# Later weight loads placed between attention steps, with one wait for each at its first use

## What was changed

The six groups of later loads leave the end of the first part and are put into the list at the start of steps 12, 18, 40, 48, 54 and 62, the constants as the fourth instead of the first. TensorE's program waits for a weight's semaphore at the first group that uses it and not again; before, every group waited for it.

```diff
-REST = [("cst",), ("wv", 2), ("wq", 2), ("w8",), ("wv", 3), ("wq", 3)]
+REST = {12: ("wv", 2), 18: ("wq", 2), 40: ("w8",), 48: ("cst",), 54: ("wv", 3), 62: ("wq", 3)}
...
         if last:
             add(("ev",) + last)
-        for e in REST:
-            add(e)
...
         for n, (c, h, s) in enumerate(its):
             st["n"] = n
+            if n in REST:
+                seq.append(REST[n])
             finish(("q", c, h // 2))
...
+        here = set()
+
+        def weights_here(name, landed):
+            if name not in here:
+                here.add(name)
+                t.wait_ge(landed, 16)
...
-                    t.wait_ge(s_wv[P], 16)
+                    weights_here(("v", P), s_wv[P])
...
-                    t.wait_ge(s_wq[P], 16)
+                    weights_here(("q", P), s_wq[P])
```

## The program it belongs to

```python
xn = _layernorm(x, axis=-1)
s = attention(xn, qkv_weights)         # 16 heads of 64, causal mask, softmax
...
amax = jnp.max(jnp.abs(xn), axis=-1, keepdims=True)
x_scale = jnp.maximum(amax, EPS) / 127.0
x_q = jnp.clip(jnp.round(xn / x_scale), -128, 127).astype(jnp.int8)
f = (x_q @ weight_q.T) * x_scale * weight_scale[None, :] + bias
...
x = x + s * silu(f)
```

## Where the time went without the edit

| what | value |
|---|---|
| time, median of 3 | 648.14 us |
| the profiled execution's own time | 648.41 us |
| its span, slowest core | 646.9 us |
| TensorE matmul busy | 588.6 us (91%) |
| ScalarE busy | 571.7 us (88%) |
| VectorE busy | 337.6 us (52%) |
| GpSimd busy | 173.9 us (27%) |
| traffic of GpSimd's DMA queue (q0) | 3.67 MB, 3.8% of 16 engines' span |

### Profiler output for the unedited kernel

The page is one execution under the profiler, slowest core; times in us unless marked ns, Lnnn a source line. Parts: engine busy times, 40 slices in busy tenths (PEclk is TensorE's granted clock), DMA queues, the critical chain, the costliest instruction groups (busy, mean ns, idle before and its releaser), DMA issues.

```text
span 646.9 us, 21606 instructions; the slowest of 8 cores (639.5 to 646.9 us)
## 1 busy us (share of the span) xinstructions
PE 588.6 (91%) x8264; PEld 356.6 (55%) x8264; DVE 337.6 (52%) x667; ACT 571.7 (88%) x678; POOL 173.9 (27%) x214
## 2 busy tenths in 40 slices
PE   2899997999999999999998999999999998988874
PEld 1799885566656566555544555545455443444443
DVE  3798740323323324557678767767666545553110
ACT  2587654899999999999999999999999997999995
POOL 2454450000000002112163343535333343141110
PEclk9999999999999999999999999999999998999998
DMA  8889936110110131643696779769767565612320
GB/s 240 274 232 266 241 47 128 29 48 24 38 42 22 40 80 37 148 109 91 147 213 162 179 178 197 200 155 203 172 149 171 149 180 116 140 40 61 92 58 17
DMA packets 110948, 82.70 MB, mean 128 GB/s; under 512 B 38016, under 2 KB 100480, under 8 KB 110848
## 3 DMA queue, kind: packets, MB, share of 16 engines
q1 hardware_dynamic: 108352, 77.61, 47.9%
q0 software_dynamic: 2352, 3.67, 3.8%
q10 hardware_dynamic: 144, 0.03, 0.0%
HBM read 55.61 MB, written 14.68 MB: 109 GB/s over the span
## 4 chain that ended last, share of the span: by engine, by line
PE 69%; ACT 9%; issue 8%; DVE 8%; DMA 3%; POOL 1%; SPq 1%; DVEq 0%; ACTq 0%; POOLq 0%
PE sT L1021 18%; PE O L1054 17%; PE sT L945 9%; ACT eT L902 8%; PE pm L912 7%; PE pm L994 7%; PE pm L916 7%; DMA w8s<-wk 2%; DVE amx L791 2%; PE O L931 1%; DVE on L859 1%; DMA xqT<-xqb 1%; DVE z L818 1%; PE pm L931 1%; DVE xnT L825 1%
## 5 line engine op out<-in xcount | busy, mean ns | idle before, releaser
L902 ACT ACTIVATE eT<-sT 128x1024 bf16<-128x1024 f32 (+1 forms) x576 | 499.8, 1002 | 22.3 <-PE sT L1021 19.7
L1054 PEld LDWEIGHTS O<-v_aug,eT 128*128 128x128 bf16 x4224 | 145.3, 98 | 91.3 <-issue 89.7
L1054 PE MATMUL O<-v_aug,eT 128*128 128x65 bf16 x4224 | 178.6, 194 | 5.6 <-DVE Wv L847 2.5
L1021 PE MATMUL sT<-xnT,kT 64*128 64x512 bf16 (+3 forms) x672 | 109.6, 372 | 15.5 <-ACT eT L902 14.9
L751 POOL TENSOR_SCALAR x<-x,rstd,nmr 128x1024 f32<-128x1024 f32 x32 | 48.0, 1499 | 186.0 <-DMA x<-x 185.8
L994 PE MATMUL pm<-w8s,xqT 128*128 128x512 bf16 x256 | 70.9, 382 | 4.5 <-DVE v_aug L809 3.0
L1021 PE MATMUL sT<-qS,kT 64*128 64x512 bf16 (+1 forms) x240 | 71.2, 357 | 2.8 <-ACT eT L902 1.5
L1021 PEld LDWEIGHTS sT<-xnT,kT 64*128 64x128 bf16 x672 | 29.0, 93 | 79.6 <-issue 73.5
L1021 PE MATMUL sT<-qring,kT 64*128 64x512 bf16 x240 | 71.2, 356 | 0.7 <-ACT eT L902 0.7
L916 PE MATMUL pm<-xnT,Wq 128*128 128x512 bf16 x240 | 65.8, 383 | 5.6 <-issue 2.4
L842 DVE RECIPROCAL linv<-O 128x4 f32<-128x4 f32 x64 | 11.6, 181 | 109.0 <-PE O L1054 108.7
(11 more groups left out here) (60 smaller groups left out, 491.1 us busy)
## 6 DMA issues: line engine op xcount, KB each, us to landing
x<-x SPq DMA_DIRECT2D x42, 512.0 KB, 4.8
out<-on SPq DMA_DIRECT2D x46, 256.0 KB, 3.6
xst<-x SPq DMA_DIRECT2D x22, 512.0 KB, 7.0
xres<-xr SPq DMA_DIRECT2D x32, 256.0 KB, 4.8
on<-out SPq DMA_DIRECT2D x21, 256.0 KB, 5.0
qS<-qring SPq DMA_DIRECT2D x40, 64.0 KB, 2.4
out<-Wv SPq DMA_DIRECT2D x10, 256.0 KB, 3.7
xnT<-xnT SPq DMA_DIRECT2D x24, 64.0 KB, 3.4
```

Of the source, the lines that this page charges most:

```text
L902: a.activation(eT[u % NE][:, span], sT[u % 3][:, span], AF.Exp).then_inc(s_exp, 1)
L1021: ins = t.matmul(sT[u % 3][:, at:at + 512 - q0], kT[64 * up:64 * up + 64, h, 2 * s + unit, :], rhs[64 * up:64 * up + 64, q0:512], start=Tr ...
L1054: ins = t.matmul(O[:, 65 * it:65 * it + 65], eT[(2 * n + blk // 2) % NE][:, o:o + 128], v_aug[:, 4 * s + blk, h, :], start=(s == 0 and blk ...
```

## A guess before measuring

From the first scores on, TensorE and ScalarE were taken as both nearly full. Load order gave 0 and the removed waits 0.5 us: 648.1 - 0.5 = 647.6 us, range 644.6 to 650.0.

## Measured

Change in run time: -0.48%.

The changed kernel takes 645.16 us (median of 14 runs, 643.13 upwards) against 648.22 us for the kernel before in the same sessions (14 runs, 645.46 to 651.96). The ratio is 0.9952, with a 95% interval of 0.9934 to 0.9969: about 3.1 us (0.5%) faster.

The account below looks back on a forecast made before the run.

Parts of the forecast that it names:

- The loads keep their time: GpSimd's later weight loads: the new positions delay none; all still go out back to back at about 90 to 94 us.
- The new order is worth nothing: Constant loads go behind the int8 weights, weights ahead leave some 1.2 us earlier; nobody gains, sum 0.
- The removed waits are worth 0.5 us: TensorE ahead of the projection groups: 56 long satisfied waits removed, 0 to 1.5 us, taken as 0.5; upper bound 7.2 us.
- The slower end: Loads held to their steps, queue traffic meets query swaps and row loads: about 652 us; slower by over 0.5%: chance 0.04.

## Review

### Why the prediction was right on the direction and the loads, and too low on the waits

The main cause of the gain is the removal of 56 waits of TensorE for weights that had landed long before. With that edit alone the kernel took 644.01 against 647.31 us (ratio 0.9941, interval 0.9920 to 0.9963), which is the full gain of the change (0.9952, interval 0.9934 to 0.9969). With each of the 64 waits written twice it took 651.74 us (1.0069, interval 1.0048 to 1.0089). By the ratios both give nearly the same price: 0.0059 x 647.31 / 56 = 0.068 us for a wait removed (0.04 to 0.09 by the interval), 0.0069 x 647.31 / 64 = 0.070 us for a wait added (0.05 to 0.09).

- **The loads keep their time: right.** The forecast was that a place in the program's order delays nothing on an engine that has no other work and no wait there. On the slowest core of each profile GpSimd issued all the later loads in one burst, from 89.96 us on before the change and between 91.89 and 96.15 us after it.
- **The new order is worth nothing: right, as far as the time goes.** With the order alone changed the kernel took 647.06 us (1.0004, interval 0.9991 to 1.0017). The forecast's reason was not complete, though. It looked only at when the weights are needed and not at what the burst does to TensorE. In the kernel before, TensorE stands still once, near 108 us, with nothing that the trace shows it waiting for: 0.73 to 2.43 us on seven of eight cores. With the new order alone this stall was gone on all but one core. It was in sight beforehand, as the 2.4 us put down to "issue" ahead of the query projections.
- **The removed waits are worth 0.5 us: too low, and the step that failed.** The forecast bounded them by TensorE's idle time ahead of the projection groups, 7.2 us, and then took 0 to 1.5 us, with 0.5 us as the likeliest, because the waits had long been satisfied and were partly hidden behind ScalarE; no row gave the price of one. But each wait is an instruction (21,606 fell to 21,550), and at many groups TensorE ran dry while it went through it: the way from the attention matmuls to a group's first matmul was 0.59 us with it and 0.47 to 0.48 us without. At others the wait cost nothing. Added up over the 60 groups between the attention steps, of which 54 lost their wait, that way (counted from the last matmul ahead) fell from 12.5 to 8.7 us, so by 3.8 us or 0.07 us a wait. The idle time of the page shows little more than half of this (5.1 us with the order alone changed, 2.9 us with the whole change), because a matmul's modelled end covers part of the way; so the 7.2 us, of which 2.4 were the stall, were large enough but no true bound. Some of the 3.8 us was hidden, as forecast, but less than half: VectorE's first and last reciprocal of the softmax sums lie 2.1 us closer together, 2.4 us with the waits alone, and ScalarE's idle time ahead of its exponentials fell from 19.4 to 15.9 us in the mean over the cores (it is 17.8 us with the order alone changed). The term should have been some 2.1 to 3.8 us in place of 0.5.
- **The slower end, loads held to their steps and traffic in the way, about 652 us: it didn't happen, and it would not have cost that.** With the loads really held to steps 12 to 62 the kernel took 646.49 us (0.9987, interval 0.9973 to 1.0001).
- **The time** of 645.16 us lay near the low end of the range of 644.6 to 650.0 us because of the one term. By its own terms the forecast reached no lower than 648.1 - 1.5 = 646.6 us; the measured time fell inside by the width of the range and not by the reasoning.

The Trainium skill, page "Perfetto Trace Analysis", section "Identifying Dependency Chains", says that an instruction that waits on several engines may have EventSemaphore instructions put ahead of it with the further conditions. The trace agrees: a group's first matmul waits for its PSUM bank and for its weights, and without the second wait TensorE has 1,054 EVENT_SEMAPHORE instructions in place of 1,110, just 56 fewer.

What stays open: the time between the first and the last reciprocal is 2.1 us shorter in the changed kernel and 2.4 us in the one with the waits alone, while the times fell by 3.1 and 3.8 us (with intervals of some 1.2 to 1.4 us to either side). The rest lies ahead of the first reciprocal, where the stall differs from core to core. That reciprocal came at 110.8 us in the mean over the cores before, at 109.8 us in the changed kernel and at 109.4 us with the waits alone; but it came at 109.8 us with the order alone changed too, and there the time didn't fall. These are single executions; how much of the rest is the stall's and how much is chance was not settled.

### What to carry to other kernels

A wait that never waits is still an instruction on its engine, and on an engine that sets the pace it can cost time (here 0.11 us at many groups, nothing at others, 0.07 us in the mean): wait for a load at its first use and not again. A place in the program's order holds nothing back on an engine that runs ahead; to spread transfers it takes a wait on the progress of the others. Small gaps that repeat (up to 0.11 us at 56 waits) get no releaser in the profile, and idle time shows only part of them; compare the starts of the same two instructions in two kernels, at every place and not at one.

### What was not expected of the hardware

The burst of six groups of loads goes together with a stall of TensorE in which the profile names nothing that it waits for. With the constants at the front of the burst it was there on seven of eight cores in the kernel before, on four with the waits alone removed (0.21 to 1.17 us) and on four with each wait written twice (0.68 to 3.13 us). In the two kernels that had the constants fourth it was there on one core each (0.76 and 0.23 us), and on none with the loads spread from 127 to 214 us.

```profile
q8 instruction: 69, 1.13, 0.7%
...
q8 instruction: 68, 1.11, 0.7%
```

The place of the stall follows the program too: it lies ahead of the second matmul of the first query group between the steps with 64 waits, ahead of the first with each wait written twice, and behind the third with 8 waits. From the first of these to the last it moves on by two matmuls, each with its weight load, and four waits fewer stand ahead of it. In all 48 traces (six kernels, eight cores) the eleventh packet of q8 is the last to land before that place, and the matmul there never starts sooner than 1.25 us after it has landed: 1.25 to 2.10 us after it on the 17 cores that stall, 1.51 to 8.27 us on the others. So these stalls are a wait for the next block of TensorE's program. That packet starts at 97.8 to 100.5 us with the loads spread, and only at 105.4 to 108.7 us in the kernel before, while the burst is landing. That the burst's transfers are what holds it back is the likely reading; no run moved this fetch alone.

The Trainium skill, page "Runtime: NRT & Kernel Launch", section "Instruction fetch mechanics", says that an engine's sequencer fetches its next block of instructions by a DMA queue of its own while it executes, mostly hidden. The trace agrees on the queue and the blocks; at this one block of 69 the fetch was not hidden.

On core 5 of the kernel before, TensorE's granted clock fell to its lower level, 1.2 GHz of 2.4, at 111.1 us, at the end of the stall of 2.43 us, for 3.4 us; so the mean between 110 and 114 us is 0.64 of full speed. Columns are the stretch, its length, busy us (instructions) of PE, PEld, DVE, ACT and POOL, the clock, DMA share and GB/s:

```profile
106.00:110.00 4.00, 2.69 (x40) 1.72 (x38) 1.09 (x3) 3.58 (x5) 0.00 (x0) 1.00 0.29 62
110.00:114.00 4.00, 2.87 (x18) 1.07 (x18) 0.22 (x2) 1.22 (x2) 0.00 (x0) 0.64 0.01 2
```

After the other stalls of that kernel, which were shorter, it stayed at 1.00. With each wait written twice it fell on the one core that stood still for longer, 3.13 us, and stayed down for 6.8 us.
